# A one-core post-norm block with windowed attention and a mixture of experts: where the value blocks are doubled, the biases added and the expert weights split

## The chip, the cores and the metric

The kernel runs on one core of a Trainium2 chip. The number that counts is the device time of one execution in microseconds (us). The profile is of one execution, taken by the hardware profiler; its times are microseconds from the start of the span unless ns is written. Engines are PE (TensorE; PEld is its weight load), DVE (VectorE), ACT (ScalarE), POOL (GpSimd) and SP (SyncE, which only issues transfers here; SPq is its queue).

## The reference

8192 tokens of width 128 (32 sequences of 256) go through attention, a layer norm, a mixture of experts and a second layer norm.

```python
# attention: 16 heads of width 8, window of 32 keys
q, k, v = x @ Wq + bq, x @ Wk + bk, x @ Wv + bv        # split in heads
scores = where((j <= i) & (i - j < 32), q @ k.T / sqrt(8), -1e30)
y = layernorm(x + softmax(scores) @ v @ Wo + bo)
# experts: 8 experts of 128 -> 512 -> 128, the best two for each token
logits = y @ gate_w
top_w, top_idx = top_k(logits, 2); top_w = softmax(top_w)
h = gelu(y @ w1[e] + b1[e]); z = h @ w2[e] + b2[e]     # for the two experts e of a token
out = layernorm(y + sum(top_w * z))
```

## The kernel before, in words

All work is written out by hand, engine by engine, with semaphores; there is no scheduler. Three stages follow each other: attention with routing, then the experts, then the combination.

**Attention** works on 64 tiles of 128 tokens. Four tiles are a quad, for which keys, queries and values are projected in one go. One loop of steps `s` runs on every engine: in step `s` TensorE computes the scores of tile `s` (`scores`, 16 small matmuls for each half of the heads), turns the exponentials of tile `s-1` (`turn_probs`), subtracts the row maxima (`shift`, which waits for VectorE's `row_max`), multiplies by the values of tile `s-1` (`weigh`) and projects tile `s-2` (`project`). Between the two halves of that comes `projections(s)`, one part of the next quad for each step: keys in a step with `s % 4 == 0`, queries in the next, then the two halves of the values (below: K step, Q step, V0 step, V1 step). All four parts use one PSUM bank, `pC`.

**Values.** Blocks of 32 queries look at 64 keys, so each value row is needed in two blocks. `projections` computes these overlapping blocks directly: 16 to 18 matmuls of 64 columns for each half quad (a 32-bit matmul is two passes, so 32 to 36 records). ScalarE then copies them into the block-diagonal tile `VB` (two copies in `split_of`), whose ones were set once.

**Keys and queries** leave `pC` as a 16-bit high part (ScalarE, `split_of`) and a low part (VectorE, `split_low`); SP spreads both over partitions (`spread_k`, 6 transfers a quad; `spread_q`, 3).

**Biases and logits.** GpSimd adds the output bias to the input tile (`add_bias`), VectorE copies the logit bias into `Y` once (`logit_bias`), and `project` is two matmuls: heads by `Wox` (128 columns of output, 8 of logits) and the input by the centred gate `Wgc` (8 columns).

**Expert weights** are loaded in one burst (`wall`, 8 transfers of 512 KB, in the first round of SP's loop) and split in high and low 16-bit halves by GpSimd in steps 4 to 19 (`split_weights`, three operations for each of 16 pieces). The expert stage waits for all of them.

**Routing** runs in batches of 8 tiles (smaller ones at the end): VectorE's chain of small operations is spread over the steps (`first_choice_high` to `tally`, `positions`) with one `layer_norm` a tile, always behind `split_low` in a step. GpSimd then sends each tile's rows to the region of their experts (`dispatch`, indirect transfers).

**Order.** Each engine's program is fixed. SP's queue is one sequence with waits in it, per quad: `spread_k(g+1)`, `load_x(g+2)`, `spread_q(g+1)`. A wait there holds all that stands behind it.

Of the kernel before, what the change touches and what calls it, by code (L numbers as in the profile page):

```python
# [7 lines left out]
ALU = mybir.AluOpType  # L8
# [25 lines left out]
FIRST, LAST = -QT, TILES + 5  # L34
BATCH_SIZES = [8] * 5 + [4] * 4 + [2] * 4
# [4 lines left out]
ZEROED = 5  # L40
# [70 lines left out]
def build(nc, x, xT_in_dram, wq, wk, wv, wo, bq, bk, bv, bo, gate_w, w1, b1, w2, b2, c_ident, c_kmask, c_qhot, c_tri, c_tab, out):  # L111
# [3 lines left out]
    with ctx:  # L115
# [12 lines left out]
        Wq, Wk, Wv = (sb(n, [P, D]) for n in ("Wq", "Wk", "Wv"))  # L128
        Wox = sb("Wox", [P, YW])
        Wg = sb("Wg", [P, NE])  # L130
        Wgc = sb("Wgc", [P, NE])
# [7 lines left out]
        bias = sb("bias", [P, YW])  # L139

# [4 lines left out]
        Q4 = sb("Q4", [P, 2, GH, QS], FP16)  # L145
        VB = sb("VB", [P, 2, 2, QT * NJ, VC])
# [43 lines left out]
        wup = sb("wup", [P, 1])  # L190
# [47 lines left out]
        m_rank = [pM[:, n:n + 8 * NE] for n in (256, 256 + 8 * NE)]  # L238
        xs = nc.dram_tensor("xs", (NE * REGION + NT, ROW), FP32, kind="Internal").ap()
# [17 lines left out]
        y_bias = sem("y_bias")  # L257
# [10 lines left out]
        vb_ones = sem("vb_ones")  # L268
# [23 lines left out]
        w_in = sem("w_in")  # L292
# [72 lines left out]
        def _(sp):  # L365
# [13 lines left out]
            sp.dma_start(Wv[:, :], wv).then_inc(consts_in, 16)  # L379
# [24 lines left out]

            sp.wait_ge(zeroed, ZEROED)
            sp.wait_ge(km_zero, 1)
            spread_k(0)
            spread_q(0)
            load_x(1)
            sp.dma_start(KM_flat[0:MR, 1, :, :], view(c_kmask, [[0, H], [1, WINDOW + QS]])).then_inc(masks_in[1], 16)  # L410
            sp.dma_start(Q4[0:MR, 1, :, :], view(c_qhot, [[0, GH], [1, QS]])).then_inc(masks_in[1], 16)
            sp.dma_start(b1_all, b1).then_inc(w_in, 16)
# [20 lines left out]
            sp.wait_ge(table_done, 1)  # L433
            sp.wait_ge(w_lo, 2 * NE)
# [51 lines left out]
        def _(pool):  # L486
            pool.memset(wup[:, :], WUP).then_inc(zeroed, 1)
# [5 lines left out]
            pool.memset(padrow[:, :, C_ID:C_ID + 1], NOWHERE).then_inc(zeroed, 1)  # L493
            pool.memset(VB[:, :, :, :, :], 0.0).then_inc(vb_zero, 1)
            pool.wait_ge(vb_zero, 1)
            for b in range(2):
                pool.memset(view(VB[64 * b:64 * b + 64, 0, b, 0, :], [[2 * QT * NJ * VC, 2], [VW, QT * NJ * 8]], HD), 1.0).then_inc(vb_ones, 1)
                pool.wait_ge(vb_ones, b + 1)
            pool.memset(b2h, 0.0).then_inc(b2_zero, 1)
            pool.memset(b2raw[:, :, :], 0.0).then_inc(b2_zero, 1)  # L500
            pool.wait_ge(bias_done, 1)

            def split_weights(e, n):

                k = 2 * e + n
                raw = wall_words[:, e, n * F:(n + 1) * F]
                up = w_up32[:, k % 2, :]
                hi, lo = (wall[:, e, (2 * n + m) * F:(2 * n + m + 1) * F] for m in range(2))
                nc.gpsimd.tensor_tensor(up, raw, view(wup[:, :], [[0, F]]), ALU.mult).then_inc(w_up, 1)
                reach(pool, w_up, k + 1)  # L510
                nc.gpsimd.tensor_copy(hi, up).then_inc(w_hi, 1)
                reach(pool, w_hi, k + 1)
                nc.gpsimd.tensor_tensor(lo, up, hi, ALU.subtract).then_inc(w_lo, 1)

            def add_bias(g):
                reach(pool, y_in[g % 3], 16 * (g // 3 + 1))
                nc.gpsimd.tensor_tensor(Y[:, g * QT:(g + 1) * QT, 0:D], Y[:, g * QT:(g + 1) * QT, 0:D], view(bias[:, 0:D], [[0, QT], [1, D]]),
                                        ALU.add).then_inc(y_bias, 1)
# [697 lines left out]
```

## Time and profile before

| | us |
|---|---|
| median of 3 runs | 824.57 |
| lowest and highest | 819.48, 826.24 |
| the profiled execution | 826.4 |
| its span | 824.3 |
| start-up, to the first tile's projection | 0 to 39 |
| attention in its steady part | 39 to 461 |
| last dispatch and tables | 461 to 482 |
| experts and combination | 482 to 824 |

The profiled execution took 2.1 us more than its span and 1.8 us more than the median. The first 39 us bring the pipeline up (the first tile's `project` starts at 39.1), the last one's at 460.4.

### The profile page before, as it was taken

The numbers are of one execution on the slowest core, as the hardware profiler recorded it, in microseconds if no ns is written. First come the engines' busy times: TensorE is split into PE (matmuls) and PEld (weight loads), VectorE is DVE, ScalarE is ACT, GpSimd is POOL, SyncE is SP. The second block draws the span as 40 slices with busy tenths as digits, with TensorE's granted clock in tenths as the row PEclk, the third lists the DMA queues.
The fourth block names the chain that finished last, engine by engine and source line by source line (L and its number), as shares of the span: only waits on it lengthen the run. The fifth ranks groups of instructions, "written<-read, shape, count | busy, mean of one in ns | idle before, by whom it ended". The sixth has DMA issues, their size and how long they took to land.

```text
span 824.3 us, 28185 instructions
## 1 busy us (share of the span) xinstructions
PE 652.9 (79%) x11217; PEld 482.8 (59%) x11217; DVE 489.8 (59%) x1434; ACT 388.2 (47%) x885; POOL 394.4 (48%) x407
## 2 busy tenths in 40 slices
PE   3989789888988888777987238888888888885786
PEld 1667466565665565544565128777787778784232
DVE  4445665645655656534555637677667776763475
ACT  1556455453544444433343036555555565552366
POOL 3118766333342343445244614555555555656464
PEclk9999999997988999969686559999999999999799
DMA  7983133331243123313200265666666666660585
GB/s 160 186 269 64 28 73 75 92 80 47 67 86 86 43 67 85 90 37 94 56 26 29 63 208 193 219 209 232 228 212 213 229 230 207 226 233 29 177 256 178
DMA packets 86214, 110.94 MB, mean 135 GB/s; under 512 B 11569, under 2 KB 64692, under 8 KB 86086
## 3 DMA queue, kind: packets, MB, share of 16 engines
q1 hardware_dynamic: 74790, 89.92, 37.5%
q0 software_dynamic: 8640, 17.06, 6.7%
q10 hardware_dynamic: 2656, 2.18, 1.2%
q8 instruction: 90, 1.47, 0.8%
q14 instruction: 38, 0.31, 0.1%
HBM read 34.38 MB, written 23.37 MB: 70 GB/s over the span
## 4 chain that ended last, share of the span: by engine, by line
PE 41%; SPq 20%; issue 13%; another core or an unknown queue 9%; DVE 8%; DMA 3%; ACT 3%; POOL 3%; ACTq 0%; POOLq 0%; DVEq 0%
PE pT L1047 7%; PE pO L1065 6%; SPq L446 6%; PE pC L1004 6%; PE pS L1037 5%; SPq L449 4%; SPq L442 4%; PE pS L1053 4%; SPq L439 3%; PE pM L1074 3%; PE pC L992 2%; PE pC L989 2%; DVE nmax L745 2%; DMA area<-zs 1%
## 5 line engine op out<-in xcount | busy, mean ns | idle before, releaser
L560 POOL DMA_INDIRECT zs<-E,dst x142 | 146.5, 1032 | 136.7 <-ACT E L666 89.0
L533 POOL DMA_INDIRECT xs<-Y,pos x128 | 124.6, 973 | 143.6 <-PE pS L1037 76.7
L625 ACT COPY PT<-pT 128x512 f32<-128x512 f32 x128 | 75.0, 586 | 131.4 <-PE pT L1047 106.7
L1155 PE MATMUL pO<-area 128*128 128x128 f16 x1704 | 115.7, 219 | 5.7 <-issue 4.9
L1155 PEld LDWEIGHTS pO<-area 128*128 128x128 f16 x1704 | 101.6, 98 | 11.6 <-issue 10.4
L1065 PEld LDWEIGHTS pO<-VB,PT 128*32 128x32 f32 x4096 | 57.1, 119 | 85.9 <-issue 83.5
L745 DVE TENSOR_REDUCE nmax<-pS 128x8 bf16<-128x512 f32 x128 | 87.5, 685 | 28.3 <-PE pS L1037 16.3
L1065 PE MATMUL pO<-VB,PT 128*32 128x18 f32 x4096 | 75.9, 194 | 28.6 <-issue 27.7
L1047 PE MATMUL pT<-ident,E 128*128 128x128 f32 x512 | 93.5, 310 | 2.3 <-issue 2.2
L940 DVE SCALAR_TENSOR_TENSOR area<-VB,area 128x1024 f16<-128x1024 f32 x71 | 87.0, 1225 | 2.4
L631 ACT ACTIVATE E<-pS 128x512 f32<-128x512 f32 x128 | 76.5, 597 | 16.7 <-PE pS L1053 9.7
L659 ACT ACTIVATE xh<-pC 128x256 f16<-128x256 f32 x71 | 28.4, 400 | 118.8 <-remote 93.4
L938 DVE TENSOR_SCALAR area<-VB 128x1024 f16<-128x1024 f32 x71 | 54.7, 770 | 47.5 <-ACT VB L677 47.2
L1047 PEld LDWEIGHTS pT<-ident,E 128*128 128x128 f32 x512 | 60.0, 153 | 17.3 <-issue 6.0
L1128 PE MATMUL pC<-ident,E 128*128 128x128 f32 x142 | 29.8, 293 | 50.2 <-DMA E<-xs 29.1
L1053 PE MATMUL pS<-nmax,ident 128*128 128x512 bf16 x128 | 55.0, 429 | 18.1 <-DVE nmax L745 14.9
L739 DVE TENSOR_TENSOR Y<-pM,Y 128x136 f32<-128x136 f32 x64 | 19.0, 296 | 79.0 <-PE pM L1075 58.0
L604 ACT COPY VB<-pC 64x512 f32<-64x512 f32 x64 | 37.2, 581 | 50.2 <-PE pC L1004 47.1
L1037 PE MATMUL pS<-area,Q 112*32 112x128 f16 x2048 | 57.3, 236 | 3.9 <-issue 3.2
L1004 PE MATMUL pC<-Wv,xT 128*64 128x64 f32 (+1 forms) x1088 | 52.8, 250 | 8.9 <-issue 8.7
L677 ACT ACTIVATE VB<-pS,area 128x256 f32<-128x256 f32 x144 | 56.9, 495 | 1.7 <-PE pS L1141 1.7
L677 ACT ACTIVATE VB<-pT,area 128x256 f32<-128x256 f32 x140 | 56.6, 529 | 0.9 <-PE pT L1141 0.6
(166 smaller groups left out, 1182.0 us busy)
## 6 DMA issues: line engine op xcount, KB each, us to landing
area<-wall SPq DMA_DIRECT2D x71, 546.0 KB
E<-xs SPq DMA_DIRECT2D x71, 132.0 KB
area<-zs SPq DMA_DIRECT2D x16, 512.0 KB, 4.6
area<-k_nat SPq DMA_DIRECT2D x96, 64.0 KB
Q<-q_nat SPq DMA_DIRECT2D x48, 128.0 KB
xT<-xT_in_dram SPq DMA_DIRECT2D x16, 256.0 KB
Y<-x SPq DMA_DIRECT2D x16, 256.0 KB
wall<-w SPq DMA_DIRECT2D x8, 512.0 KB, 7.4
```

Of the source, the lines that this page charges most:

```text
L533: nc.gpsimd.indirect_dma_start(xs, bass.IndirectOffsetOnAxis(ap=pos[:, c, t:t + 1], axis=0), Y[:, t, 0:ROW], None).then_inc(rows_out[t % B ...
L560: nc.gpsimd.indirect_dma_start(zs, bass.IndirectOffsetOnAxis(ap=dst[:, u, n:n + 1], axis=0), zrow[:, v, n, :], None, bounds_check=TOPK * T ...
L631: nc.scalar.activation(E[:, t % 2, a * 512:(a + 1) * 512], pS[:, a, :], ACT.Exp, scale=SCORE_SCALE).then_inc(exp_done, 1)
L677: last = nc.scalar.activation(G[:, w, c, :], bank[:, half, k * NT:(k + 1) * NT], ACT.Gelu, scale=1 / (UP * WUP), bias=b1_now[:, g % WBUFS, ...
L745: nc.vector.tensor_reduce(out=nmax[:, t % 2, a * HALF:(a + 1) * HALF], in_=pS[:, a, :].rearrange("p (h k) -> p h k", k=KEYS), axis=AX.X, o ...
L940: nc.vector.scalar_tensor_tensor(out=flat(Hl, w), in0=flat(G, v), scalar=UP, in1=flat(Hh, w), op0=ALU.mult, op1=ALU.subtract).then_inc(hl_ ...
L1004: last = nc.tensor.matmul(pC[rows, m * 64:(m + 1) * 64], keys, Wv[:, b * 64:(b + 1) * 64], start=True, stop=True, skip_group_check=True)
L1037: last = nc.tensor.matmul(pS[32 * j:32 * j + 32, a, n * GL * KEYS:(n + 1) * GL * KEYS], Q4[0:KC, g % 2, gh, c:c + WINDOW], KM[0:KC, g % 2, ...
L1047: last = nc.tensor.transpose(view(pT[:, a, :], [[P, NJ], [1, WINDOW]], hp * WINDOW), E[:, t % 2, k * P:(k + 1) * P], ident[:, :])
L1053: nc.tensor.matmul(pS[:, a, :], ident16[:, :], view(nmax[:, t % 2, a * HALF:(a + 1) * HALF], [[1, HALF], [0, KEYS]]), start=False, stop=Tr ...
L1065: last = nc.tensor.matmul(pO[32 * hp:32 * hp + 32, t % 2, (a * NJ + j) * OC:(a * NJ + j + 1) * OC], PT[:, t % 2, a, j, hp * WINDOW:(hp + 1 ...
L1155: last = nc.tensor.matmul(o, hp[:, v, c, n * P:(n + 1) * P], wts2[:, part, c, :], start=False, stop=(c == FC - 1 and part == 0 and hp is Hl))
```

## The change

The values of a half quad become two matmuls of 136 columns over natural rows (128 value columns and 8 logit columns, since `Wgc` now lies beside `Wv` in `Wvg`). ScalarE copies the values to `v_nat` and the logits to `Y`. SP stores `v_nat` to a DRAM window `vwin` and loads it back twice into `VB`, so that the transfers make the overlapping blocks; `weigh` waits for these loads. All biases come in through one 16-bit matmul of 96 rows in `project` (bias split in three 16-bit parts), in place of the gate matmul, of `add_bias` and of `logit_bias`. ScalarE makes the scaled and high halves of the expert weights, VectorE the low ones, one piece every second step from step 8 on; their loads are spread over four quads. On VectorE `split_low` moves behind the routing; in the first steps the folding of the gate moves ahead of the value projection.

```diff
 # SP
+            def spread_v(g, h):
+                if 0 <= g < QUADS:
+                    p, r = g % 2, WINDOW + h * QS // 2
+                    reach(sp, v_done, 2 * g + h + 1)
+                    for n in range(2):
+                        reach(sp, vb_in[p][n], 32 * (g // 2))
+                    sp.dma_start(vwin[p, r:r + QS // 2, :].rearrange("(n t) c -> t n c", n=QT // 2),
+                                 v_nat[:, p, h * QT // 2:(h + 1) * QT // 2, :]).then_inc(vwin_out[p][h], 16)
+            def gather_v(g, h):
+                if 0 <= g < QUADS:
+                    p, m, r = g % 2, h * QT * NJ // 2, h * QS // 2
+                    reach(sp, vwin_out[p][h], 16 * (g // 2 + 1))
+                    reach(sp, pv_full, 2 * QT * (g - 1))
+                    for b in range(2):
+                        sp.dma_start(VB[64 * b:64 * b + 64, p, b, m:m + QT * NJ // 2, :],
+                                     view(vwin[p, r:r + 2 * WINDOW, b * VC:(b + 1) * VC], [[WINDOW * 2 * VC, QT * NJ // 2], [1, VC]])).then_inc(vb_in[p][h], 16)
...
                 spread_q(g + 1)
-                if g == 0:
-                    for n, w in enumerate((w1, w2)):
-                        for e in range(0, NE, 2):
-                            sp.dma_start(wall_words[:, e:e + 2, n * F:(n + 1) * F], w[:, e:e + 2, :]).then_inc(w_in, 16)
+                for h in range(2):
+                    spread_v(g + 1, h)
+                    gather_v(g + 1, h)
+                if g < NE // 2:
+                    e = 2 * g
                     for n, w in enumerate((w1, w2)):
+                        sp.dma_start(wall_words[:, e:e + 2, n * F:(n + 1) * F], w[:, e:e + 2, :]).then_inc(w_in[g], 16)
 # GpSimd: split_weights and add_bias go
-                nc.gpsimd.tensor_tensor(up, raw, view(wup[:, :], [[0, F]]), ALU.mult).then_inc(w_up, 1)
-                nc.gpsimd.tensor_copy(hi, up).then_inc(w_hi, 1)
-                nc.gpsimd.tensor_tensor(lo, up, hi, ALU.subtract).then_inc(w_lo, 1)
-                nc.gpsimd.tensor_tensor(Y[:, g * QT:(g + 1) * QT, 0:D], Y[:, g * QT:(g + 1) * QT, 0:D], view(bias[:, 0:D], [[0, QT], [1, D]]),
-                                        ALU.add).then_inc(y_bias, 1)
 # ScalarE, split_of and a new split_high(s) behind exps(s, 1)
-                    for b in range(2):
-                        last = nc.scalar.copy(view(VB[64 * b:64 * b + 64, p, b, n * NJ, :], [[VW, 2 * NJ * 8], [1, HD]]),
-                                              pC[64 * b:64 * b + 64, :].rearrange("p (h d) -> p h d", d=HD))
+                    nc.scalar.copy(v_nat[:, p, n:n + 2, :].rearrange("p n (h c) -> p n h c", c=VW)[:, :, :, 0:HD], both[:, :, 0:D].rearrange("p n (h d) -> p n h d", d=HD))
+                    nc.scalar.copy(Y[:, g * QT + n:g * QT + n + 2, D:YW], both[:, :, D:YW]).then_inc(v_done, 1)
...
+                    nc.scalar.mul(up, wall_words[:, e, n * F:(n + 1) * F], WUP).then_inc(w_up, 1)
+                    reach(act, w_up, k + 1)
+                    nc.scalar.copy(wall[:, e, 2 * n * F:(2 * n + 1) * F], up).then_inc(w_hi, 1)
 # VectorE, order in a step; bias_parts (9 small operations, once) for logit_bias
-                split_low(s)
+                weight_low(s)
...
                             layer_norm(t, k)
+                split_low(s)
 # TensorE
-                    for m in range(2 * NJ):
-                        c = n * P + m * WINDOW
-                        for b in range(2):
-                            for half in range(1 if c else 2):
...
-                                last = nc.tensor.matmul(pC[rows, m * 64:(m + 1) * 64], keys, Wv[:, b * 64:(b + 1) * 64],
-                                                        start=True, stop=True, skip_group_check=True)
+                    for m in range(2):
+                        last = nc.tensor.matmul(pC[:, 256 * m:256 * m + YW], x_at[:, (n + m) * P:(n + m + 1) * P], Wvg[:, :], start=True, stop=True, skip_group_check=True)
...
-                    reach(pe, v_done, 2 * (g + 1))
+                    reach(pe, vb_in[g % 2][t % QT // 2], 32 * (g // 2 + 1))
...
-                    reach(pe, attnT_done, t + 1)
                     reach(pe, r1_done, t)
-                    nc.tensor.matmul(m_out, attnT[:, t % 2, :], Wox[:, :], start=True, stop=False, skip_group_check=True)
-                    nc.tensor.matmul(pM[:, D:YW], xT[:, g % 3, c:c + P], Wgc[:, :], start=False, stop=True, skip_group_check=True).then_inc(proj_full, 1)
+                    reach(pe, bias_split, 3)
+                    nc.tensor.matmul(m_out, ones16[0:96, :], bias3[:, :], start=True, stop=False, skip_group_check=True)
+                    reach(pe, attnT_done, t + 1)
+                    nc.tensor.matmul(m_out, attnT[:, t % 2, :], Wox[:, :], start=False, stop=True, skip_group_check=True).then_inc(proj_full, 1)
```

TensorE in a V0 step, from the second half of `turn_probs` to the end of `project` (`pC` holds the values, `pM` the projection), before:

```order
L1047 MATMUL pT<-ident,E 128x4x32 x4
L1053 MATMUL pS<-nmax,ident16 128x512
L1065 MATMUL pO<-VB,PT 32x18 x16
L1004 MATMUL pC<-Wv,xT 32x64 x4
L1004 MATMUL pC<-Wv,xT 64x64 x14
L1053 MATMUL pS<-nmax,ident16 128x512
L1065 MATMUL pO<-VB,PT 32x18 x16
L1074 MATMUL pM<-Wox,attnT 128x136
L1075 MATMUL pM<-Wgc,xT 128x8
```

The same step after the change (L1092 is `shift`, L1104 `weigh`, L1113 the bias):

```order
L1086 MATMUL pT<-ident,E 128x4x32 x4
L1092 MATMUL pS<-nmax,ident16 128x512
L1104 MATMUL pO<-VB,PT 32x18 x16
L1044 MATMUL pC<-Wvg,xT 128x136 x2
L1092 MATMUL pS<-nmax,ident16 128x512
L1104 MATMUL pO<-VB,PT 32x18 x16
L1113 MATMUL pM<-bias3,ones16 128x136
L1115 MATMUL pM<-Wox,attnT 128x136
```

Eighteen value matmuls are two, and the gate matmul behind the projection is a bias matmul ahead of it.

VectorE in a K step with routing, from the second row maximum's follow-up to the next tile's residual, before:

```order
L788 BN_AGGR mv<-stats 128x2
L773 SCALAR_TENSOR_TENSOR k_nat<-pC,kb,k_nat 128x512
L809 TENSOR_TENSOR hot_even<-tab,idx 128x64
L810 SCALAR_TENSOR_TENSOR rest<-hot_even,Y 128x64
L813 TENSOR_REDUCE vals<-rest 128x8
L814 TENSOR_TENSOR same<-rest,vals 128x64
L792 TENSOR_SCALAR Y<-Y,mv,rstd 128x128
L739 TENSOR_TENSOR Y<-pM,Y 128x136
```

The same place after the change:

```order
L832 BN_AGGR mv<-stats 128x2
L853 TENSOR_TENSOR hot_even<-tab,idx 128x64
L854 SCALAR_TENSOR_TENSOR rest<-hot_even,Y 128x64
L857 TENSOR_REDUCE vals<-rest 128x8
L858 TENSOR_TENSOR same<-rest,vals 128x64
L836 TENSOR_SCALAR Y<-Y,mv,rstd 128x128
L809 SCALAR_TENSOR_TENSOR k_nat<-pC,kb,k_nat 128x512
L775 TENSOR_TENSOR Y<-pM,Y 128x136
```

The low half of the keys (L773, now L809) stands behind the routing and the layer norm.

SP's queue for the third quad before (`area` holds the keys, `Q` the queries; the words in brackets are the semaphores waited for):

```order
L394 DMA area<-k_nat 8x8x512 [waits scores_full,k_split]
L394 DMA area<-k_nat 8x8x512 x5
L369 DMA xT<-xT_in_dram 128x512 [waits proj_full]
L370 DMA Y<-x 128x4x128
L403 DMA Q<-q_nat 16x8x512 [waits scores_full,q_split]
L403 DMA Q<-q_nat 16x8x512 x2
```

The same after the change:

```order
L406 DMA area<-k_nat 8x8x512 [waits scores_full,k_split]
L406 DMA area<-k_nat 8x8x512 x5
L381 DMA xT<-xT_in_dram 128x512 [waits proj_full]
L382 DMA Y<-x 128x4x128
L415 DMA Q<-q_nat 16x8x512 [waits scores_full,q_split]
L415 DMA Q<-q_nat 16x8x512 x2
L423 DMA vwin<-v_nat 128x2x144 [waits vb_in_0_1,vb_in_0_0,v_done]
L432 DMA VB<-vwin 64x8x72 [waits pv_full,vwin_out_0_0]
L432 DMA VB<-vwin 64x8x72
L423 DMA vwin<-v_nat 128x2x144 [waits vb_in_0_1,vb_in_0_0,v_done]
L432 DMA VB<-vwin 64x8x72 [waits pv_full,vwin_out_0_1]
L432 DMA VB<-vwin 64x8x72
```

Two stores and four loads with their waits stand in SP's queue between one quad's queries and the next quad's keys.

## Rows read from the trace of the kernel before

**Rows 1.** Busy time by stretch: start and end, length, busy us of each engine, clock, DMA

```profile
39.00:461.00 422.00, 354.06 (x7908) 244.16 (x7907) 236.83 (x819) 191.35 (x334) 191.29 (x202) 0.88 0.31 75
101.00:128.00 27.00, 24.20 (x639) 16.96 (x638) 16.85 (x57) 15.12 (x27) 13.02 (x13) 1.00 0.35 80
343.00:362.00 19.00, 13.88 (x265) 9.75 (x252) 6.86 (x27) 6.04 (x11) 11.01 (x12) 0.69 0.18 50
482.00:824.00 342.00, 274.36 (x2936) 223.40 (x2936) 224.16 (x547) 181.40 (x522) 179.15 (x174) 0.96 0.62 205
```

**Rows 2.** Groups by line, 39 to 461: busy us, mean ns, idle before, what ended it

```profile
L1004 PE MATMUL pC<-Wv,xT 128*64 128x64 f32 (+1 forms) x984 | 47.4, 246 | 8.9 <-issue 8.7
L1074 PE MATMUL pM<-Wox,attnT 128*128 128x136 f32 x128 | 36.1, 368 | 3.4 <-DVE attnT L764 3.0 <-issue 0.4
L604 ACT COPY VB<-pC 64x512 f32<-64x512 f32 x59 | 34.3, 581 | 46.1 <-PE pC L1004 43.0 <-remote 2.8
L625 ACT COPY PT<-pT 128x512 f32<-128x512 f32 x124 | 72.6, 586 | 129.9 <-PE pT L1047 105.1 <-remote 22.8 <-issue 2.0
L792 DVE TENSOR_SCALAR Y<-Y,mv,rstd 128x128 f32<-128x128 f32 x62 | 28.0, 467 | 0.4
L773 DVE SCALAR_TENSOR_TENSOR k_nat<-pC,kb,k_nat 128x512 f16<-128x512 f32 x14 | 10.5, 751 | 34.1 <-ACT k_nat L593 34.1
```

**Rows 3.** Timeline of PE, one V0 step at full clock: start, length, operation

```profile
104.75 0.45 PE L1065 MATMUL pO<-VB,PT 128*32 128x18 f32 x32
105.02 1.29 PE L1004 MATMUL pC<-Wv,xT 128*32 128x64 f32 x36
106.25 0.39 PE L1053 MATMUL pS<-nmax,ident 128*128 128x512 bf16 x1
...
107.45 0.32 PE L1085 MATMUL pM<-hot,ones 128*128 128x56 bf16 x7
```

**Rows 4.** Timeline of PE's weight loads, the end of the next step

```profile
113.59 0.30 PEld L1074 LDWEIGHTS pM<-Wox,attnT 128*128 128x128 f32 x2
113.82 0.31 PEld L1075 LDWEIGHTS pM<-Wgc,xT 128*128 128x128 f32 x2
114.14 0.23 PEld L1037 LDWEIGHTS pS<-area,Q 112*32 112x32 f16 x16
```

**Rows 5.** Timeline, VectorE around the same V0 step and a K step, POOL beside it

```profile
104.78 0.68 DVE L745 TENSOR_REDUCE nmax<-pS 128x8 bf16<-128x512 f32 x1
...
119.71 0.75 DVE L773 SCALAR_TENSOR_TENSOR k_nat<-pC,kb,k_nat 128x512 f16<-128x512 f32 x1 [2.92 <-ACT k_nat L593]
120.20 1.16 POOL L513 TENSOR_TENSOR wall<-w_up,wall 128x512 f16<-128x512 f32 x1
120.38 1.06 DVE L792 TENSOR_SCALAR Y<-Y,mv,rstd 128x128 f32<-128x128 f32 x1
```

**Rows 6.** Who waited for whom, 39 to 461: us in total, times, longest

```profile
DVE q_nat L777 <- ACT q_nat L597: 39.8, 14, 5.2
PEld pS L1053 <- DVE nmax L745: 20.2, 26, 3.4
PE pS L1053 <- DVE nmax L745: 14.5, 17, 3.2
```

**Rows 7.** SP's queue, 60 to 455: what it waited for

```profile
SPq L394 <- DVE k_nat L773: 147.9, 13, 16.2
```

**Rows 8.** Transfers by line, whole span: KB each, us from issue to landing

```profile
area<-c_kmask SPq DMA_DIRECT2D x1, 1088.0 KB, 11.8
xs<-padrow SPq DMA_DIRECT2D x5, 132.0 KB, 7.1
out<-area SPq DMA_DIRECT2D x16, 256.0 KB, 2.5
```

**Rows 9.** DMA queues, 470 to 477 (528-byte packets for the most part): packets, MB, share of 16 engines

```profile
q10 hardware_dynamic: 1088, 0.54, 25.8%
```

**Rows 10.** Timeline of the start: SP's queue and the first tile of the second quad

```profile
21.14 0.70 SPq L410 DMA_DIRECT2D area<-c_kmask  x1
...
31.03 4.08 SPq L394 DMA_DIRECT2D area<-k_nat  x6
35.16 0.44 SPq L369 DMA_DIRECT2D xT<-xT_in_dram  x1
...
37.57 1.88 SPq L403 DMA_DIRECT2D Q<-q_nat  x3
...
44.54 0.41 PE L1037 MATMUL pS<-area,Q 112*32 112x128 f16 x16
```

More of the change, by code:

```diff
@@ L39 @@
 BIG = 1e30
-ZEROED = 5
+ZEROED = 4
 NE, F, TOPK = 8, 512, 2
@@ L267, in build @@
         q4_in = [sem("q4_in_even"), sem("q4_in_odd")]
-        vb_ones = sem("vb_ones")
+        v_ones = sem("v_ones")
+        vpad_out = sem("vpad_out")
+        vwin_out = [[sem(f"vwin_out_{p}_{h}") for h in range(2)] for p in range(2)]
+        vb_in = [[sem(f"vb_in_{p}_{h}") for h in range(2)] for p in range(2)]
         scores_full = sem("scores_full")
@@ L291, in build @@
         pos_done = sem("pos_done")
-        w_in = sem("w_in")
+        w_in = [sem(f"w_in_{n}") for n in range(NE // 2)]
+        b1_in = sem("b1_in")
         w_up = sem("w_up")
@@ L536, in _ @@
             for s in range(LAST):
-                if s % QT == 0 and live(s):
-                    add_bias(s // QT)
                 for k, (t0, size) in enumerate(BATCHES):
@@ L713, in centre, with bias_parts, then @@
                 nc.vector.tensor_tensor(Wgc[:, :], Wg[:, :], pM[:, 0:NE], ALU.subtract).then_inc(setup_rd, 1)
-            def logit_bias():
+            def bias_parts():
                 dve.wait_ge(bias_done, 1)
-                nc.vector.tensor_copy(Y[:, :, D:YW], view(bias[:, D:YW], [[0, TILES], [1, NE]])).then_inc(y_bias, 1)
+                steps = [0]
+                def then(ins):
+                    steps[0] += 1
+                    ins.then_inc(bias_step, 1)
+                    dve.wait_ge(bias_step, steps[0])
+                then(nc.vector.memset(bias3[:, :], 0.0))
+                then(nc.vector.tensor_copy(bias_part[:, 0, :], bias[:, :]))
+                then(nc.vector.tensor_tensor(bias_left[:, 0, :], bias[:, :], bias_part[:, 0, :], ALU.subtract))
+                then(nc.vector.tensor_copy(bias_part[:, 1, :], bias_left[:, 0, :]))
+                then(nc.vector.tensor_tensor(bias_left[:, 1, :], bias_left[:, 0, :], bias_part[:, 1, :], ALU.subtract))
+                then(nc.vector.tensor_copy(bias_part[:, 2, :], bias_left[:, 1, :]))
+                for n in range(3):
+                    nc.vector.tensor_copy(bias3[32 * n:32 * n + 1, :], bias_part[32 * n:32 * n + 1, n, :]).then_inc(bias_split, 1)
             def biases():
@@ L778, in split_low, with weight_low @@
                                                    op0=ALU.add, op1=ALU.subtract).then_inc(q_split, 1)
+            def weight_low(s):
+                k, rest = divmod(s - 1 - SPLIT_FROM, SPLIT_EVERY)
+                if rest == 0 and 0 <= k < 2 * NE:
+                    e, n = k // 2, k % 2
+                    reach(dve, w_hi, k + 1)
+                    nc.vector.tensor_tensor(wall[:, e, (2 * n + 1) * F:(2 * n + 2) * F], w_up32[:, k % 2, :], wall[:, e, 2 * n * F:(2 * n + 1) * F],
+                                            ALU.subtract).then_inc(w_lo, 1)
             def spread(t):
@@ L1101, in _ @@
                 weigh(s - 1, 0)
-                projections(s)
                 if s == FIRST + 2:
                     fold()
+                projections(s)
                 shift(s, 1)
```

74 lines of the change are left out of this document (39 added, 35 removed).

## The prediction

> **What bounds the kernel now.** I read the stretches first, then the groups by line, then one undisturbed step, then the waits. Attention's steady part, 39 to 461, is half of the span, and TensorE is busy for 354 of its 422 us, VectorE for 237, ScalarE and GpSimd for 191 each [rows 1]. The change leaves the experts and the combination (482 to 824) as they are: what they need of it, the split weights, was and will be ready long before. So everything is decided in attention and in the start-up. A quad takes 422/16 = 26.4 us. Two stretches show what it loses: from 101 to 128 TensorE is busy for 24.2 of 27 us at a granted clock of 1.00, that is 2.4 GHz throughout; from 343 to 362 it is busy for 13.9 of 19 us at 0.69, that is 1.2 GHz for much of it [rows 1]. In the first kind TensorE's own sequence sets the step: between the shift and the next scores it waits for next to nothing. The second kind starts with pauses in TensorE's stream that the profile puts down to no engine, and the clock falls behind them. VectorE comes second: TensorE waited 14.5 us for the row maximum at the matmul and 20.2 us at its load [rows 6].
>
> **TensorE, values.** A half quad's 16 or 18 two-pass matmuls take 47.4 us busy and 8.9 us of idle time inside the group [rows 2], over 29 half quads: 1.94 us each. In the undisturbed step it is 105.02 to 106.25, or 1.23 us [rows 3]. The new pair has the shape of L1074 (128 rows, 136 columns, 32-bit): one of these takes 36.1/64 = 0.56 us to its end [rows 2], and the next load may start 0.23 us after its own (113.59 to 113.82) [rows 4]. So the pair occupies 0.46 us and ends after 0.79. By the groups the gain is 56.3 - 29 x 0.79 = 33 us; by the undisturbed step it is 29 x (1.23 - 0.46) = 22. I take 33, since pauses are counted per group and most of the instructions in which they fall go.
>
> **TensorE, biases.** The gate matmul holds TensorE for 0.32 us a tile (113.82 to 114.14) [rows 4]. The 16-bit bias matmul of 136 columns has no row; seven 16-bit ones of up to 56 columns took 0.32 us together, 0.05 each, and one of 512 columns 0.39 [rows 3]. Near the first: 0.10 us, and it runs while TensorE would wait for the turned heads. Gain 64 x 0.22 = 14 us, between a gain of 17 and a loss of 4.
>
> **VectorE, order.** In K and Q steps VectorE stood 2.4 to 2.8 us for ScalarE's high half, 34.1 us for the keys' low half [rows 2] and 39.8 for the queries' [rows 6], and behind it queued the routing, the layer norm and then the next tile's residual and row maximum. Now the routing fills that wait, as the order shows. What it can give back is TensorE's wait for row maxima, 14.5 to 20 us; I take half, 8 us (0 to 20). The low half itself comes later, but the next user of its bank has a step's time: 120.46 is its end [rows 5], and the next matmul into that bank stands behind the following step's scores. GpSimd's splitting goes, and with it such collisions as a layer norm of 1.06 us beside a GpSimd operation of 1.16 [rows 5], against a mean of 0.467 [rows 2]. VectorE's idle share covers that; I give it nothing.
>
> **What is added.** ScalarE gets two operations of 128x512 in 16 steps, 2 x 0.586 us by L625, and loses two of 0.581 for each half quad against one of half the size and a small one [rows 2]. It idles 129.9/124 = 1.05 us ahead of each copy of the exponentials [rows 2], which hides most: +3 us (0 to 19, if nothing hid it). VectorE gets one operation of 128x512 in 16 steps, 0.75 us at most by L773 [rows 2], 12 us; it is idle for 44% of the stretch [rows 1], so +4 (0 to 12). GpSimd's removal is off the path.
>
> **Values through DRAM.** In the steady part `weigh` needs the blocks three steps after the values were projected, some 15 us; a store of 256 KB lands after 2.5 us [rows 8], and a loaded queue moves 528-byte packets at 0.258 x 16 x 7 us/1088 = 27 ns of an engine each [rows 9]. The loads are 32768 packets of 288 bytes in all: at 27 ns 55 us of all 16 engines over 422, on top of a share of 0.31 [rows 1]. Hidden, cost nothing.
>
> **Start-up.** Here the cover is thin. SP issued the second quad's masks at 21.14 and they took 11.8 us to land [rows 8, 10]. Now two round trips of a store and two loads stand ahead, at some 5 us each. Masks then go out at about 32 and land at 44, the second quad's keys leave at about 40 instead of 31.03 and its queries at about 45 instead of 37.57, and land near 50. Scores of the second quad started at 44.54 [rows 10]. That is +5 us (from -1, because the value projections there get shorter, to +8).
>
> **What is late next.** In the undisturbed step the second row maximum ended at 104.78 + 0.68 = 105.46 [rows 5]; with the new pair TensorE arrives at its shift at 105.02 + 0.46 = 105.48. The whole cut of 0.77 us fits there, and nothing beyond it. In K and Q steps VectorE already ends last. So of the three gains (33 + 14 + 8 = 55) I count three tenths as given back, +16 (0 to 30).
>
> **Sum.** -55 + 16 + 3 + 4 + 5 = -27 us, against the profiled execution's 826.4: 799. The median stood 1.8 us under that execution, so 798.
>
> **Rivals.**
> - *The whole cut arrives and the clock rises.* Fewer instructions, fewer pauses, shorter half-speed stretches. TensorE's busy time after the cut is about 354 - 47 = 307 us; from a granted 0.88 to 0.94 it shrinks by 20, half of it on the path. -55 + 12 - 10 = -53: 772. For it speaks 101 to 128 at 1.00; against it the row maximum that is next.
> - *The clock falls.* TensorE has less to do in a step whose length others then set, and 343 to 362 shows half speed beside a busy share of 73% [rows 1]. From 0.88 to 0.80 the 307 us become 31 longer, two thirds on the path, +20: 819. Against it: the two shares are those of stretches with and without pauses, not of short and long steps. The Trainium skill ("TensorE: Matmul & The Clock Gate", section "Why this matters for your kernels") asks for matmuls that follow each other closely, since idle gaps bring half rate back. By that rule this rival would be the outcome; rows 1 agree that gaps and the low clock go together, and do not show that a lighter step is a gap.
> - *VectorE sets the step anyway.* The values give the 22 us of the undisturbed step, half of it kept, biases and order 6 together, and 12 are added: 17 - 12 = 5: 820. The change then does on the path little of what it does to TensorE. For it: the margin of 0.02 us above.
> - *SP's queue sets the quad* (slower). Its issues take 4.08 + 0.88 + 1.88 = 6.8 us a quad [rows 10], and six more at up to 0.70 make 11.0. Between a store and its loads SP stands for the landing, twice a quad, with the next keys behind it. At 2.5 us that is 16 of 26.4 us, and SP now idles 147.9/13 = 11.4 us a quad for the keys alone [rows 7]. At 7.1, as the pad rows landed [rows 8], it is 25; from 7.7 us on SP is the bound, and at 9.5, between the pads and the masks, a quad takes 30 us: 15 x 3.6 = +54: 879. Against it: those two landed in the start's crowd, at a share near full. The Trainium skill ("DMA: Bandwidth & Descriptors", section "Specifications") puts the size for full rate at 512 bytes and a read-modify-write below it. The 288-byte loads would then cost more than the row's 27 ns; if twice, 110 us of the engines instead of 55, a share near 0.6. No row shows packets of that size.
>
> **How the numbers follow.** The forecast has a chance of 0.50 with a range of its own from 783 to 812; whole cut 0.17, falling clock 0.17, VectorE 0.10, SP's queue 0.06. Leaving out SP's queue, the lower half of the whole cut and the ends of the rest gives 768 to 822. About 1% is what a measurement of this kernel can tell from no change, so below 816.3 is faster: the forecast, the whole cut and less than half of the falling clock and of the VectorE case, 0.77. Within 1% lies the rest of these two, 0.16; slower 0.07.
>
> **What would show it.** In the new profile: the value pair at about 0.8 us a half quad to its end instead of 1.94; no gate matmul, a bias matmul of 0.1 us; the low halves waiting under 1 us for ScalarE; little waiting of TensorE for a row maximum; SP's waits for landings near 3 us with idle time left for the keys; the second quad's scores at about 50. Wrong it would be if TensorE waited for `VB`'s loads after the first quad, if the granted clock of the steady part left 0.84 to 0.92, or if pauses without a cause took the time that the values gave up.

## The result and the profile after

The changed kernel takes **800.18 us** (median of 10 runs, 797.62 to 804.47) against 824.79 for the kernel before (10 runs on the same chip): a ratio of 0.971, 95% interval 0.968 to 0.975. The forecast was 798, its range 768 to 822. The profiled execution took 798.27 us with a span of 796.5. From the first tile's heads matmul in `project` to the last tile's, attention takes 393.4 us (36.88 to 430.27) instead of 421.1 (38.74 to 459.81); the rest is as long as it was.

Stretches of the changed kernel (columns as in [rows 1]): first the whole steady part, then 6 us at the start of the third quad.

```profile
37.00:441.00 404.00, 325.31 (x6980) 210.18 (x6979) 235.84 (x869) 184.07 (x365) 136.19 (x148) 0.87 0.53 116
67.00:73.00 6.00, 4.68 (x116) 3.17 (x114) 2.62 (x9) 2.87 (x7) 0.00 (x0) 1.00 0.91 152
```

Against [rows 1] TensorE is busy 29 us less, GpSimd 55 us less, the granted clock over the whole is the same (0.87 and 0.88), and the DMA share has gone from 0.31 to 0.53. (The changed kernel's stretch reaches 11 us beyond its last projection, the other's 1 us.) The second stretch stands at 0.91; the kernel before had this in the same 6 us:

```profile
67.00:73.00 6.00, 6.00 (x150) 3.96 (x150) 4.02 (x13) 3.81 (x8) 5.71 (x7) 1.00 0.01 3
```

Groups by line of the changed kernel, 37 to 441 (busy us, mean ns, idle before): values, bias, heads, scores, shift, weigh, then the two low halves and the layer norm.

```profile
L1044 PE MATMUL pC<-Wvg,xT 128*128 128x136 f32 x116 | 25.0, 330 | 3.8 <-issue 3.4
L1113 PE MATMUL pM<-bias,ones 96*128 96x136 bf16 x64 | 15.3, 240 | 1.5 <-DVE where L883 1.5
L1115 PE MATMUL pM<-Wox,attnT 128*128 128x136 f32 x128 | 31.4, 330 | 1.0 <-DVE attnT L800 1.0
L1076 PE MATMUL pS<-area,Q 112*32 112x128 f16 x1952 | 56.2, 235 | 13.8 <-issue 11.4 <-DMA Q<-q_nat 2.3
L1092 PE MATMUL pS<-nmax,ident 128*128 128x512 bf16 x122 | 50.6, 415 | 11.7 <-DVE nmax L781 9.8 <-issue 1.8
L1104 PE MATMUL pO<-VB,PT 128*32 128x18 f32 x3968 | 77.9, 192 | 32.8 <-issue 30.9 <-ACT PT L636 0.2
L809 DVE SCALAR_TENSOR_TENSOR k_nat<-pC,kb,k_nat 128x512 f16<-128x512 f32 x14 | 10.5, 751 | 25.7 <-ACT k_nat L605 25.7
L813 DVE SCALAR_TENSOR_TENSOR q_nat<-pC,qb,q_nat 128x512 f16<-128x512 f32 x14 | 10.5, 751 | 27.5 <-ACT q_nat L609 27.5
L836 DVE TENSOR_SCALAR Y<-Y,mv,rstd 128x128 f32<-128x128 f32 x64 | 20.9, 343 | 4.1 <-POOL rstd L543 3.7
```

The same groups of the kernel before that [rows 2] leave out (39 to 461):

```profile
L1075 PE MATMUL pM<-Wgc,xT 128*128 128x8 f32 x128 | 20.2, 229 | 0.2 <-issue 0.2
L1037 PE MATMUL pS<-area,Q 112*32 112x128 f16 x1952 | 54.6, 235 | 3.7 <-issue 3.2 <-ACT E L631 0.5
L1053 PE MATMUL pS<-nmax,ident 128*128 128x512 bf16 x122 | 52.4, 430 | 17.7 <-DVE nmax L745 14.5 <-issue 3.1
L1065 PE MATMUL pO<-VB,PT 128*32 128x18 f32 x3968 | 73.7, 194 | 28.5 <-issue 27.7
```

With idle time, the values went from 56.3 us to 28.8, gate, bias and heads from 59.9 to 49.2 in sum, and the idle time ahead of the shift fell by 6.0. But ahead of the scores it **rose by 10.1** and `weigh` took 8.5 more. That is where gains were given back. The same TensorE time in two stretches, from the second quad's first scores to the sixth's, and from there to the last heads matmul, the kernel before and then the changed one:

```profile
44.54:137.26 92.72, 80.85 (x2058) 55.79 (x2057) 53.67 (x168) 50.17 (x89) 58.44 (x62) 0.98 0.43 101
137.26:459.81 322.55, 266.88 (x5703) 183.35 (x5702) 180.74 (x642) 137.66 (x240) 131.97 (x140) 0.85 0.26 64
```

```profile
52.59:144.03 91.44, 79.77 (x1803) 51.72 (x1803) 52.70 (x173) 50.27 (x100) 13.60 (x14) 0.88 0.70 156
144.03:430.27 286.24, 238.28 (x5059) 153.78 (x5058) 173.33 (x652) 130.73 (x258) 114.02 (x124) 0.89 0.47 104
```

Up to the second quad's first scores the changed kernel takes 9.9 us longer (from its first heads matmul, 15.7 against 5.8), over the next four quads it is only 1.3 us shorter, and all the rest of the gain, 36.3 us, comes from the sixth quad on. One of the slow quads shows why. SP's queue of the changed kernel around the third quad (start, length, line):

```profile
65.20 2.25 SPq L415 DMA_DIRECT2D Q<-q_nat  x3
67.58 0.50 SPq L423 DMA_DIRECT2D vwin<-v_nat  x1
73.70 2.23 SPq L432 DMA_DIRECT2D VB<-vwin  x2
```

and TensorE at the same place:

```profile
71.50 0.45 PE L1115 MATMUL pM<-Wox,attnT 128*128 128x136 f32 x2
73.30 0.41 PE L1076 MATMUL pS<-area,Q 112*32 112x128 f16 x16 [1.35 <-issue]
```

The queries left at 65.20 to 67.45, the quad's first scores started at 73.30, just before the store of the values that was issued behind them had landed (73.70). The profile calls this idle time "issue", but the semaphore updates in the trace name the queries: the last one for the queries of the second to fifth quads came at 52.35, 73.21, 94.67 and 119.07, and the quads' first scores started at 52.59, 73.30, 95.01 and 119.16. In three of these quads TensorE stood idle for it (2.26, 1.35 and 5.22 us); in the fourth quad it was busy until then. From the sixth quad on no quad's first scores had idle time ahead of them. Waits of the changed kernel, 37 to 441 (us, times, longest), SP's for the store first:

```profile
SPq L432 <- DMA vwin<-v_nat: 67.2, 22, 7.9
```

From 46 to 128, the second to fifth quads, this is the only thing SP waits for; neither keys nor queries ever keep it waiting there:

```profile
SPq L432 <- DMA vwin<-v_nat: 35.9, 8, 7.9
```

TensorE and VectorE over 37 to 441 again:

```profile
PEld pS L1092 <- DVE nmax L781: 12.1, 10, 7.6
PE pS L1092 <- DVE nmax L781: 9.8, 6, 7.3
DVE ones L757 <- DMA b2raw<-b: 7.5, 1, 7.5
```

SP stands 3.1 us a time for the store, as forecast, but 5.6 to 7.9 us for the first store of the second to fifth quads. Of TensorE's waits for the row maximum, at the matmul and at its load, 7.3 and 7.6 us are one event in the start: VectorE stood 7.5 us for the b2 rows, which the first values' round trips had pushed back in SP's queue.

### The profile page after: what moved, and what is told of

Same layout as the page of the kernel before. It is cut to its first block, busy times and chain, and to the rows that moved or that the text cites. A ratio compares the mean times of both kernels' runs of the same rounds, so it can differ in the third digit from the quotient of the medians.

```text
span 796.5 us, 26306 instructions
## 1 busy us (share of the span) xinstructions
PE 620.3 (78%) x10193; PEld 445.8 (56%) x10193; DVE 481.5 (60%) x1458; ACT 379.9 (48%) x917; POOL 331.4 (42%) x341
## 4 chain that ended last, share of the span: by engine, by line
PE 34%; SPq 26%; issue 13%; DMA 9%; another core or an unknown queue 9%; DVE 4%; POOL 3%; ACT 1%; ACTq 0%; POOLq 0%; DVEq 0%
PE pT L1086 7%; PE pO L1104 7%; SPq L486 6%; DMA vwin<-v_nat 5%; PE pS L1076 5%; SPq L489 4%; SPq L482 4%; SPq L479 4%; PE pS L1092 3%; PE pC L1044 2%; PE pC L1034 2%; PE pM L1115 2%; SPq L406 2%; PE pC L1037 1%
## 5 line engine op out<-in xcount | busy, mean ns | idle before, releaser
L572 POOL DMA_INDIRECT zs<-E,dst x142 | 149.0, 1050 | 136.5 <-ACT E L688 84.1
L1104 PEld LDWEIGHTS pO<-VB,PT 128*32 128x32 f32 x4096 | 59.0, 117 | 89.9 <-issue 86.3
L1104 PE MATMUL pO<-VB,PT 128*32 128x18 f32 x4096 | 79.6, 192 | 32.8 <-issue 30.9
L1076 PE MATMUL pS<-area,Q 112*32 112x128 f16 x2048 | 59.1, 237 | 14.1 <-issue 11.4
L1092 PE MATMUL pS<-nmax,ident 128*128 128x512 bf16 x128 | 53.4, 417 | 12.7 <-DVE nmax L781 10.8
L541 POOL TENSOR_TENSOR var_eps<-mv,eps 128x8 f32<-128x8 f32 (+2 forms) x13 | 2.6, 202 | 136.1 <-DVE mv L832 136.1
L1076 PEld LDWEIGHTS pS<-area,Q 112*32 112x32 f16 x2048 | 33.5, 101 | 37.5 <-issue 31.4
```

The costliest lines, as they stand in the source:

```text
L572: nc.gpsimd.indirect_dma_start(zs, bass.IndirectOffsetOnAxis(ap=dst[:, u, n:n + 1], axis=0), zrow[:, v, n, :], None, bounds_check=TOPK * T ...
L1076: last = nc.tensor.matmul(pS[32 * j:32 * j + 32, a, n * GL * KEYS:(n + 1) * GL * KEYS], Q4[0:KC, g % 2, gh, c:c + WINDOW], KM[0:KC, g % 2, ...
L1092: nc.tensor.matmul(pS[:, a, :], ident16[:, :], view(nmax[:, t % 2, a * HALF:(a + 1) * HALF], [[1, HALF], [0, KEYS]]), start=False, stop=Tr ...
L1104: last = nc.tensor.matmul(pO[32 * hp:32 * hp + 32, t % 2, (a * NJ + j) * OC:(a * NJ + j + 1) * OC], PT[:, t % 2, a, j, hp * WINDOW:(hp + 1 ...
```

## Experiments

The kernels ran in three groups, each group on one chip. In the second and third group the changed kernel itself ran beside them (799.19 and 796.56 us); in the first it did not, and there the kernel before took 814.55 us (803.67 to 829.25), so this group is read among its own.

**First group.** VectorE's scaling of the b2 rows put off:

```diff
-                if s == 2:
+                if s == 24:
                     biases()
```

> The changed kernel, but VectorE's scaling of the b2 rows, which waited 7.5 us for their load, is done in step 24 instead of step 2. Theory (two waits stand one behind the other at the start): TensorE's wait of 7.3 us for the row maximum goes, but the second quad's queries still land at 52.6 us, so the scores of tile 4 start where they did and the time stays at 798 to 800 us. Rival (the b2 rows alone are the loss of the start): tile 4's scores start near 46 us and the time falls by 6 to 7 us, to about 793.

Measured: 790.17 us (789.42 to 794.68). Its trace has the second quad's scores at 51.73, after 4.31 us of waiting for the queries:

```profile
51.73 0.62 PE L1076 MATMUL pS<-area,Q 112*32 112x128 f16 x16 [4.31 <-DMA Q<-q_nat]
```

The trace spoke for the first theory; the time was below even the rival's 793. Of the 8.7 us between the spans of the two profiled executions (787.8 and 796.5), 6.1 lie behind the last heads matmul (427.74 and 430.27), where the edit changes nothing. The repeat below decides.

The start's order in SP's queue:

```diff
             load_x(1)
+            sp.dma_start(KM_flat[0:MR, 1, :, :], view(c_kmask, [[0, H], [1, WINDOW + QS]])).then_inc(masks_in[1], 16)
+            sp.dma_start(Q4[0:MR, 1, :, :], view(c_qhot, [[0, GH], [1, QS]])).then_inc(masks_in[1], 16)
             sp.wait_ge(vpad_out, 32)
...
+                if g == 1:
+                    sp.dma_start(b1_all, b1).then_inc(b1_in, 16)
...
```

(the lines taken from their old places, and those for b2 and the filler rows, are left out; `biases()` is in step 24 as above).

> The changed kernel with another order at the start: the second quad's masks are issued ahead of the first quad's values, the b1 and b2 rows and the filler rows behind the second quad's loads, and VectorE scales the b2 rows in step 24. Theory (SP's order sets the start): the second quad's keys leave near 33 us and its queries near 38, its scores start at 45 to 46 us instead of 52.6, and the time falls by 6 to 8 us, to 792 to 794. Rival (the masks' 11.8 us transfer now stands ahead of the values' store): the first quad's blocks come late and the gain is 2 us or less, 798 or more.

Measured: 789.23 us (786.94 to 793.47), level with the kernel above. The store now stood behind the masks, issued at 23.32 and awaited until 34.40, and the first quad's `weigh` waited for its blocks; the second quad's scores came at 54.2. The rival's mechanism, seen in TensorE's row:

```profile
38.30 0.63 PE L1104 MATMUL pO<-VB,PT 128*32 128x18 f32 x32 [6.43 <-DMA VB<-vwin]
```

The expert weights through ScalarE's DMA queue:

```diff
-                        sp.dma_start(wall_words[:, e:e + 2, n * F:(n + 1) * F], w[:, e:e + 2, :]).then_inc(w_in[g], 16)
...
                 split_high(s)
+                if s % QT == 0 and 0 <= s < 2 * NE:
+                    g = s // QT
...
+                        act.dma_start(wall_words[:, e:e + 2, n * F:(n + 1) * F], w[:, e:e + 2, :]).then_inc(w_in[g], 16)
```

> The changed kernel, but the expert weights (1 MB in each of the first four quads) are loaded through ScalarE's DMA queue instead of SP's, in the same quads. Theory (behind the weights in SP's queue the store of the values lands late, SP stands for it and the next keys with it): steps of 8.3, 7.4, 12.4 and 13.0 us in the first five quads come back to about 6, SP's longest wait for the store falls from 7.9 to under 4 us, and the time falls by 6 to 12 us, to 788 to 794. Rival (the 16 DMA engines are shared whatever the queue, or the long steps have another cause): within 2 us of the changed kernel, 798 to 802.

Measured: 799.71 us (10 runs, 794.62 to 803.25), some 10 us over the two kernels above and within the rival's range. SP's longest wait for the store was 9.8 us and the long steps stayed (13.0, 10.0, 11.8 us). The theory that the weights' place in SP's queue makes the landing late fell. Whether the weights' bytes do is not tested by it, since they move in the same quads. The Trainium skill ("DMA: Bandwidth & Descriptors", section "Issuing engines are not separate DMA queues") says that transfers run on the same 16 engines whoever issues them; this run agrees. Why it is slower than the two kernels above was not settled.

VectorE's low halves back ahead of the routing:

```diff
+                split_low(s)
                 weight_low(s)
                 for k, (t0, size) in enumerate(BATCHES):
...
-                split_low(s)
```

> The changed kernel with VectorE's low halves of keys and queries put back ahead of the routing, where they stood before. Theory of the prediction (VectorE's order is worth 8 us): 806 to 810 us, and TensorE waits some 15 to 20 us for the row maximum at its load again. Rival (the order does nothing, since VectorE still waits 25.7 and 27.5 us for ScalarE's high halves in the changed kernel): 798 to 802.

Measured: 799.60 us (798.76 to 801.80), 9.4 us over the first kernel of the group. Shift and scores of this kernel, 37 to 441, then of that first one:

```profile
L1076 PE MATMUL pS<-area,Q 112*32 112x128 f16 x1952 | 55.5, 237 | 9.1 <-issue 6.8 <-DMA Q<-q_nat 2.3
L1092 PE MATMUL pS<-nmax,ident 128*128 128x512 bf16 x122 | 51.7, 423 | 25.0 <-DVE nmax L781 20.4 <-issue 4.3
```

```profile
L1076 PE MATMUL pS<-area,Q 112*32 112x128 f16 x1952 | 55.9, 235 | 17.3 <-issue 12.9 <-DMA Q<-q_nat 4.3
L1092 PE MATMUL pS<-nmax,ident 128*128 128x512 bf16 x122 | 50.3, 412 | 6.1 <-DVE nmax L781 3.7 <-issue 2.2
```

The row maximum's wait comes back (20.4 us, of which 6.8 are the one event of the b2 rows, which the first kernel does not have), and 8 us of it are saved again ahead of the scores. Against the changed kernel itself, whose b2 rows stand where this one's do, the idle time ahead of shift and scores is 34.1 us instead of 25.5: 8.6 us for the order. The time doesn't show it safely: the kernel with the weights on ScalarE's queue, which has the new order, took as long as this one (799.71), and neither had the changed kernel beside it.

**Second group**, beside the changed kernel:

> The changed kernel itself, unaltered, as the control for the runs beside it, on the same chip. Expected 797 to 803 us if this chip runs it as the first one did; the other kernels of this group are judged against it.

Measured: 799.19 us (797.82 to 806.16), ratio 0.974 (0.967 to 0.981).

The bias added by GpSimd instead of the product:

```diff
-                    nc.tensor.matmul(m_out, ones16[0:96, :], bias3[:, :], start=True, stop=False, skip_group_check=True)
...
+                nc.gpsimd.tensor_tensor(Y[:, g * QT:(g + 1) * QT, 0:YW], Y[:, g * QT:(g + 1) * QT, 0:YW], view(bias[:, :], [[0, QT], [1, YW]]),
+                                        ALU.add).then_inc(y_bias, 1)
```

> The changed kernel without the three-part bias product on TensorE: GpSimd adds the bias to the residual rows and the logits, one operation of 128x544 for each quad. Theory (TensorE sets most steps, and the bias matmul holds it for 15.3 us busy and 1.5 us idle in the changed kernel): 10 to 15 us below the control. Rival (the matmul runs while TensorE would wait for the turned heads, as the prediction put it): within 3 us of the control.

Measured: 799.58 us (796.90 to 806.48): level, as the rival had it, though not for its reason. One undisturbed step of the changed kernel, TensorE, where the product is there, and of this one, where it isn't:

```profile
86.27 0.73 PE L1044 MATMUL pC<-Wvg,xT 128*128 128x136 f32 x4
86.84 0.38 PE L1092 MATMUL pS<-nmax,ident 128*128 128x512 bf16 x1
87.15 0.45 PE L1104 MATMUL pO<-VB,PT 128*32 128x18 f32 x32
87.53 0.23 PE L1113 MATMUL pM<-bias,ones 96*128 96x136 bf16 x1
87.60 0.45 PE L1115 MATMUL pM<-Wox,attnT 128*128 128x136 f32 x2
87.97 0.41 PE L1076 MATMUL pS<-area,Q 112*32 112x128 f16 x16
```

```profile
90.83 0.45 PE L1112 MATMUL pO<-VB,PT 128*32 128x18 f32 x32
91.21 0.50 PE L1121 MATMUL pM<-Wox,attnT 128*128 128x136 f32 x2
```

From the start of the product to that of the heads are 0.07 us (87.53 to 87.60), and the heads' row is 0.45 instead of 0.50. The group's "240 ns" runs to the end of each matmul, over the starts of the next; it is not the time that the engine is held. The theory had taken the one for the other. (64 x 0.07 is 4.5 us; GpSimd's 15 additions in its place, 20.0 us in all, may hide some of that.)

The weights' split back on GpSimd, in the same steps:

```diff
-                split_high(s)
-                weight_low(s)
+                nc.gpsimd.tensor_tensor(up, raw, view(wup[:, :], [[0, F]]), ALU.mult).then_inc(w_up, 1)
+                nc.gpsimd.tensor_copy(hi, up).then_inc(w_hi, 1)
+                nc.gpsimd.tensor_tensor(lo, up, hi, ALU.subtract).then_inc(w_lo, 1)
```

> The changed kernel with the weights' split back on GpSimd, three operations of 128x512 in each of the 16 steps in which ScalarE and VectorE do it now. Theory of the prediction (the split costs 3 us on ScalarE and 4 on VectorE): 5 to 9 us below the control. Rival (GpSimd's 45 us of splitting slow VectorE and the dispatch by as much, so the move off GpSimd paid for itself): within 3 us of the control or up to 5 above it.

Measured: 798.68 us (794.45 to 801.47): level. Its layer norm shows what GpSimd's 45 us cost:

```profile
L833 DVE TENSOR_SCALAR Y<-Y,mv,rstd 128x128 f32<-128x128 f32 x62 | 27.4, 457 | 0.4
```

against 20.8 us and 344 ns for the changed kernel beside it: 7 us of VectorE, as much as the 7 that the split adds to ScalarE and VectorE in the forecast. That the two cancel is a reading; the run shows only that the sum is level. The Trainium skill ("GPSIMD Engine Reference", section "1. Specifications") has GpSimd's interfaces to SBUF shared with VectorE, with contention for VectorE's instructions in a two-port mode or with two SBUF inputs; these rows agree with it, though they don't tell which of the two it is.

The value pair issued twice:

```diff
-                    for m in range(2):
+                    for m in (0, 1, 0, 1):
                         last = nc.tensor.matmul(pC[:, 256 * m:256 * m + YW], x_at[:, (n + m) * P:(n + m + 1) * P], Wvg[:, :], start=True, stop=True, skip_group_check=True)
```

> The changed kernel with each pair of value matmuls issued twice, the second time with the same result. The pair takes 25.0 us busy and 3.8 idle over 29 half quads. Theory (TensorE's sequence sets the steps, seven tenths of what is taken from it reach the end): 10 to 20 us above the control. Rival (the queries' landing or VectorE sets the steps, and half or more of what TensorE saved on the values is given back): 0 to 7 us above the control.

Measured: 808.90 us (802.06 to 813.05), 9.7 over the changed kernel. TensorE in an undisturbed step:

```profile
89.75 0.45 PE L1104 MATMUL pO<-VB,PT 128*32 128x18 f32 x32
90.13 1.19 PE L1044 MATMUL pC<-Wvg,xT 128*128 128x136 f32 x8
91.16 0.38 PE L1092 MATMUL pS<-nmax,ident 128*128 128x512 bf16 x1
```

From the values' start to the shift are 1.03 us with two pairs and 0.57 with one (86.27 to 86.84): a pair holds TensorE for 0.46 us. 29 half quads make 13.3 us, of which 9.7 arrive, a little over seven tenths and just under the theory's range; the runs' spread leaves room for half of it or all. In the two profiled executions the way from the first heads matmul to the last is 12.4 us longer (407.8 against 395.4). So TensorE's sequence sets most V steps.

**Third group**, the changed kernel beside them again:

> The changed kernel itself again, as the control for the three beside it on the same chip: 797 to 803 us.

Measured: 796.56 us (791.50 to 803.48), ratio 0.967 (0.960 to 0.974).

> The changed kernel with VectorE's scaling of the b2 rows in step 24, once more, now beside its control. The first time it took 790 us, but without a control on its chip, and its trace showed the second quad's scores at 51.7 us, hardly earlier. Theory of the trace (the queries' landing sets that start with or without the wait): 0 to 3 us below the control. Rival (the first time's 9 us are real and stand somewhere else in the kernel): 6 to 10 us below the control.

Measured: 800.08 us (798.23 to 806.94), not faster than the 796.56 beside it. That is outside both ranges, but it speaks against the rival's 6 to 10 us. The trace shows why nothing is gained; TensorE now waits for the second quad's queries all the longer:

```profile
54.48 0.62 PE L1076 MATMUL pS<-area,Q 112*32 112x128 f16 x16 [6.55 <-DMA Q<-q_nat]
```

The 790 of the first group is put down to that chip.

The queries ahead of the next loads in SP's queue:

```diff
-                load_x(g + 2)
                 spread_q(g + 1)
+                load_x(g + 2)
```

> The changed kernel with one exchange in SP's queue: the spreading of the next quad's queries goes ahead of the loads of the quad after it (512 KB), instead of behind them. Theory (with shorter value steps the scores of a new quad wait for its queries, which land 6 to 8 us after their issue; TensorE idles 14 to 16 us ahead of the scores against 3.9 before the change, and this is where the gain was given back): TensorE's idle time ahead of the scores falls under 8 us and the time by 5 to 12 us against the control. Rival (the queries' landing is slow because of what the other queues move, or because SP stands for the store): idle time ahead of the scores stays above 12 us and the time within 2 us of the control.

Measured: 807.38 us (801.83 to 809.52), 10.8 **slower**. Neither theory had that. SP's queue in this kernel, to be held against the changed kernel's above:

```profile
68.61 2.47 SPq L415 DMA_DIRECT2D Q<-q_nat  x3
71.12 0.59 SPq L381 DMA_DIRECT2D xT<-xT_in_dram  x1
72.16 0.38 SPq L382 DMA_DIRECT2D Y<-x  x1
72.67 0.41 SPq L423 DMA_DIRECT2D vwin<-v_nat  x1
81.64 1.32 SPq L432 DMA_DIRECT2D VB<-vwin  x2
```

```profile
79.72 0.62 PE L1076 MATMUL pS<-area,Q 112*32 112x128 f16 x16 [5.72 <-issue]
```

The queries land no sooner (8.6 us behind their last issue, against 5.9 in the changed kernel's rows above); the likely reason is that the loads behind them are on the same engines, whose share is 0.78 from 37 to 125 us (0.73 in the changed kernel beside it). And the 512 KB now stand ahead of the store: from its issue to its loads are 9.0 us instead of 6.1, and everything behind it, the next quad's keys too, leaves later. SP's wait over the stretch is 81.3 us (longest 10.2) against 63.9 (7.6) beside it. So bringing the queries forward in SP's queue doesn't bring their landing forward, and what stands ahead of the store lengthens SP's standing.

Exchange and new start together, with the lines of the second experiment for b1, b2 and the filler rows:

```diff
                 split_high(s)
+                if s == -1:
+                    act.dma_start(KM_flat[0:MR, 1, :, :], view(c_kmask, [[0, H], [1, WINDOW + QS]])).then_inc(masks_in[1], 16)
+                    act.dma_start(Q4[0:MR, 1, :, :], view(c_qhot, [[0, GH], [1, QS]])).then_inc(masks_in[1], 16)
```

> The exchange of the queries and the next loads, and a new start: the second quad's masks through ScalarE's queue in step -1, the b1 and b2 rows and the filler rows behind the third quad's loads, VectorE's scaling of the b2 rows in step 24. Theory (start and queries are two separate losses): the second quad's scores start at 45 us or earlier instead of 52 to 54, and the time is 12 to 20 us below the control. Rival (the masks collide with the values' store whatever the queue): second quad's scores at 50 or later, and no more than 4 us below the kernel with the exchange alone.

Measured: 804.35 us (803.25 to 807.74), 3.0 below the exchange alone; the second quad's scores came at 50.8. This is the rival's outcome. No kernel of the second and third group beat the changed one beside it by more than the runs spread.

## Why the prediction was right, and where it was not

The total held: 28.1 us between the two profiled executions, 27 in the sum. Part of that is luck. By the rows above (busy and idle time of a group) values, biases and shift gave 27.5 + 10.7 + 7.8 = 46 us where the forecast had 55, and scores and `weigh` took back 11.7 + 8.5 = 20 where the forecast took off 16 + 3 + 4 + 5 = 28. Both sides were some 8 or 9 us too large.

- **Values, -33: somewhat too large.** The rows give 27.5 us. Counted in the timelines from the values' start to the next operation's start, the 29 half quads took 53.3 us before and 23.7 after, 29.6 less (waits that fall in there included). The 22 us of the undisturbed step would have been too little: 17 of the 29 half quads before the change took 1.5 us or more, and not 1.23. The pair holds TensorE for 0.46 us, as forecast; its 0.79 to the end was too short, since its own group reads 28.8/29 = 0.99 by the count that made 1.94.
- **Biases, -14: 10.7 by the rows, and wrong in reason.** In the undisturbed step the gate's 0.32 us go and the product's 0.07 come: 64 x 0.25 = 16 us. Nothing waited for turned heads there (1.0 us in all); the product is cheap because it holds the engine so briefly.
- **VectorE's order, -8: 7.8 by the shift's rows** (the start's one event of 7.3 us in them), 8.6 by the idle time of the kernel with the order undone. The sign to look for failed: the low halves still stand 1.8 and 2.0 us for ScalarE, not under 1. What the move does is in the wait for the row maximum.
- **ScalarE +3, VectorE +4: nothing in sum.** The collisions with GpSimd, to which the forecast gave nothing, were 7 us of VectorE's busy time.
- **Values through DRAM, "hidden, cost nothing": the step that failed.** The blocks never came late, as forecast (the closest came 0.8 us ahead of `weigh`, in the fourth quad). But the engines' share rose by 0.22 instead of 0.13, SP stood for the stores, and the queries of the second to fifth quads landed late: 8.8 us of idle time ahead of three quads' first scores, of the 10.1 more in all. SP's queue set these quads, 35.9 us of its 82 (46 to 128) being waits for the stores. From the sixth quad on the values go the same way, at a share of 0.47, and no quad's first scores wait. What is different by then is that the start's loads and the expert weights are in. The change loads 1 MB of weights behind the values in each of SP's first four rounds (58.5, 79.7, 102.6 and 125.9), and the forecast had no term for that. The kernel before moved the same 4 MB mostly between 40 and 60 us. No run took the weights out of these quads, so how much of the lateness is theirs and how much the values' stays open. The values' packets themselves were cheaper than the estimate of 27 ns: the trace's 32768 of 288 bytes took 21.8 ns in the mean, 45 us of all 16 engines. The rest of the rise in share comes from the store's packets, slower packets of the others and the shorter stretch.
- **Start-up, +5: 8.** The second quad's scores went from 44.54 to 52.59. The masks were not what they waited for last; the queries were, behind the same crowd, with the wait for the b2 rows hidden beside it.
- **Given back, +16: about the right size, the wrong place.** 11.7 us are ahead of and in the scores. The row maximum, which was to be next, is not it: without the start's one event TensorE waits 2.5 us for it at the matmul. The 8.5 us more for `weigh`, half busy and half idle time, came for the most part from the sixth quad on; no run shows their cause.

Of the rivals, the clock did not move over the whole steady part. Within it, it went from 0.98 to 0.88 in the second to fifth quads, where TensorE now stood for the queries, and from 0.85 to 0.89 behind them. SP's queue, given 0.06, was right in kind for the second to fifth quads: 6.1 to 8.5 us from the first store's issue to its loads, near its bound of 7.7. From the sixth on the first store of a quad took 5.7 us or less, so it never set the quads for good. The Trainium skill ("DMA: Bandwidth & Descriptors", section "Specifications") wants at least 512 bytes for full rate; here 288 bytes in 21.8 ns are 13.2 bytes a ns against 17.0 for 528 in 31.1: less, but no doubling of the cost.

## What to carry to other kernels

A matmul's row in a group runs to its end, which can lie behind the start of the next; what it costs the sequence is the distance from its start to the next one's start. One undisturbed step shows that cost at its lowest; what a change saves is counted over all steps (29.6 us here, and not 22). When work moves from an engine to DMA, look at who else lands in that stretch: the new bytes were never waited for, the queries beside them were, and only while the start's loads or the expert weights were under way too. And putting large loads ahead of a transfer on which the issuing queue itself waits cost time here (10.8 us).

## What the runs showed of the hardware

- A bf16 matmul of 96 rows and 136 columns ahead of a 32-bit one with 128 rows holds TensorE for 0.07 us, while its row reads 0.23.
- VectorE's 128x128 layer norm takes 0.34 us in the mean with GpSimd free of tensor work and 0.46 with 45 us of it in the stretch.
- Queries that are issued ahead of 512 KB of loads on the same queue landed 8.6 us after their last issue in the third quad, later than the 5.9 with these loads ahead of them.
